# An audio tower on one core: expert choice started two tiles ahead of its routing, gate weights spread by DMA, expert weights prepared during attention

## The chip, the cores and the metric

The kernel runs on one core of one Trainium2 chip. The metric is the time of one execution on the device in microseconds (us). The engines are TensorE (PE; its weight loads are PEld), VectorE (DVE), ScalarE (ACT), GpSimd (POOL) and SyncE (SP), whose queue SPq issues the DMAs.

## What is computed

The program is a chain of five stages over 16 samples of 256 tokens, 4096 tokens of 128 channels in all. The stages concerned are the last three. Cut to what matters, the reference says:

```python
# expert choice: 8 experts, each takes its 1024 most probable tokens
probs = softmax(x_flat @ Wr, axis=0)
vals, idx = top_k(probs.T, 1024)
h = gelu(einsum(x_flat[idx], W1) + b1)               # 128 -> 512
weighted = vals[..., None] * (einsum(h, W2) + b2)    # 512 -> 128
output = zeros.at[idx].add(weighted)
# attention: 8 heads of 64, mixed by th1 before and th2 after the softmax
# experts: 64 experts of 64 hidden channels, top 6 per token, and one shared of 256
comb = softmax of the 6 largest of (x @ w_gate.T), zero elsewhere
y = (silu(x @ w1[e]) * (x @ w3[e])) @ w2[e]
out = sum_e comb[:, e] * y_e + silu(x @ w_sg.T) * (x @ w_su.T) @ w_sd.T
```

Each stage reads a layer norm of the running sum and adds its result to it.

## The kernel before, in words

A residual R (tokens on partitions) and its normalised transpose XT (channels on partitions) stay in SBUF through the whole program. Every stage is a block with one program per engine; the order on each engine is written out by hand, and semaphores join them. Tokens go in tiles of TOK = 512, so there are TILES = 8 tiles; attention goes by the 16 samples.

**Expert choice** (`expert_choice_stage`) does not gather. Every expert computes every token and a weight that is zero for tokens not chosen multiplies its output. The weights come from a search on DVE for the 1024th largest probability of each expert: 30 rounds (BITS), each a compare with a count (L1528), a matmul on PE that sums the counts (L1401), and an update (L1531, L1534). Between the rounds PE runs one step of `early` each: three matmuls in single-pass fp32 of the hidden layer (`hid`, L1372 to L1374, high and low halves of weights and tokens) and, from the second expert on, one fp32 matmul of the output layer (`out`, L1385). Thirty-two steps are one tile. ACT applies gelu (L1480) and keeps tile 0's outputs in `u` (`keep_out`, L1470). When the weights `wt` are known (L1553), SP stores them in DRAM and loads them back spread over all 128 partitions, 2 MB a tile (`load`, L1289), into two buffers `wb`. Then DVE multiplies and adds tile 0 from `u` (L1565, L1578) and all later tiles straight from PSUM (L1567). While PE works at tile T, it turns tile T-1's sum (`turn`, L1413, after expert 1) and its layer norm (`back`, L1421, after expert 4); in between DVE runs `resid` (L1583), `stats` and `apply` (L582), and POOL the reciprocal root. `out` of expert g waits until the part of expert g-2 is out of its PSUM buffer.

**Attention** (`attention_stage`) runs 16 samples of 8 groups each. POOL has one multiply per group there (`scale_mix`, L1724), a copy and a bias row per sample and the root (L575).

**Experts** (`experts_stage`) packs two experts into a chunk of 128 hidden channels: PAIRS = 32 chunks and 2 shared ones, CH = 34 per tile. For each chunk c, PE does

```python
P1 = w1h*xh + w1l*xh + w1h*xl      # L2187 to L2189, gate half
P3 = w3h*xh + w3l*xh + w3h*xl      # L2196 to L2198, up half
PW = pick * parts                  # L2204, the two experts' weights spread over the channels
PO += w2h*hh + w2l*hh + w2h*hl     # L2214 to L2216, down
```

and the others: ACT `x_s = silu(P1)` (L2270), DVE `x_hx = x_s * P3` (L2385) and `x_hf = x_hx * PW` (L2393, not for shared chunks), ACT the rounded copy `x_hh` (L2277), POOL the remainder `x_hl = x_hf - x_hh` (L2138). PE issues `up(c + 2)` and then `down(c)`. Beside the chunks each tile computes the next tile's top 6: PE scores (L2163, c = 8), DVE `gate_top` (c = 10), `gate_mask` (c = 12, from L2325), ACT four exponentials with a table load on either side (`gate_exp`, c = 14, L2258), DVE `gate_weights` (c = 16, from L2340), PE `gate_turn` (L2171, c = 18), ACT the copy `x_cf` (L2264), DVE `gate_split` (c = 21). ACT copies the sum out of PO at the tile's end (`copy_sum`, L2282) ahead of the next tile's first `x_hh`. The weights come as 24 pieces of 128x544 (SP, L2113); DVE splits each into a high and a low part (L2370, L2372): two rounds of three pieces ahead of the first chunk, six more within tile 0, one every four chunks.

## Time and profile before

| | us |
|---|---|
| median of 3 runs | 3843.76 (3839.61 to 3846.86) |
| the profiled execution, its own time | 3836.26 |
| its span in the trace | 3834.5 |
| expert choice, from the search's start to its last step | about 1998 to 2481 |
| attention | about 2488 to 3101 |
| experts | about 3102 to 3834 |

The trace is of one execution. Times in it count from the span's start. A group row gives what an operation's busy time was and how long its engine sat idle ahead of it, and for whom. Ends of matmuls are modelled, so that starts are the better measure of their pace.

### The profile page before, as it was taken

Reading aid. Unit: us, or ns where it says so; the run is one execution under the profiler, and the core shown is the slowest. Engines: PE = TensorE matmul, PEld = TensorE weight load, DVE = VectorE, ACT = ScalarE, POOL = GpSimd, SP = SyncE. Lnnn points to the kernel's source line nnn. Section 1 sums busy time; section 2 is a strip of 40 time slices with the busy share of each in tenths; the row PEclk is TensorE's granted clock in tenths of the full one; section 3 lists DMA queues with packets and bytes.
Section 4 is the critical chain, followed back from the end, with each engine's and each line's share of the span. In section 5 each row is a group of like instructions: output and inputs, shape, how many; then the busy total and the mean of one; then the engine's idle time right before and its main releaser. Section 6 shows DMA issues by size and latency. Waiting matters only on the chain. (4 is left out here: it accounts for less than half of the span.)

```text
span 3834.5 us, 43838 instructions
## 1 busy us (share of the span) xinstructions
PE 3381.5 (88%) x12415; PEld 1808.2 (47%) x12415; DVE 2354.0 (61%) x3903; ACT 1717.6 (45%) x2989; POOL 1925.0 (50%) x1461
## 2 busy tenths in 40 slices
PE   8788886499899999999868999899999968999999
PEld 3334443233233333333334555455655546777777
DVE  1688887388787888788844222244444456666665
ACT  0355553355445545544423444344444434554544
POOL 0698885378777877777740000011111124555555
PEclk9899998698888899888869999899999989999999
DMA  1000000111111111111113122000000010000000
GB/s 28 0 9 5 8 4 0 68 67 55 56 45 67 55 55 57 53 55 55 45 46 68 27 39 44 16 1 1 0 0 0 1 54 21 4 4 4 4 4 6
DMA packets 31286, 108.15 MB, mean 28 GB/s; under 512 B 4568, under 2 KB 9304, under 8 KB 22576
## 3 DMA queue, kind: packets, MB, share of 16 engines
q1 hardware_dynamic: 31152, 106.52, 9.3%
q8 instruction: 66, 1.08, 0.1%
q14 instruction: 68, 0.56, 0.0%
HBM read 103.75 MB, written 2.75 MB: 28 GB/s over the span
## 5 line engine op out<-in xcount | busy, mean ns | idle before, releaser
L787 POOL TENSOR_TENSOR hc<-hs,Cs 128x1024 f32<-128x1024 f32 x256 | 616.6, 2415 | 272.8 <-DVE hs L1136 165.0
L884 PE MATMUL PY<-hc,ident 128*128 128x512 f32 x1024 | 577.3, 692 | 86.2 <-POOL hc L787 81.1
L1136 DVE TENSOR_TENSOR_SCAN hs<-dA,dbx 128x1024 f32<-128x1024 f32 x256 | 585.4, 2287 | 28.2 <-ACT dA L1031 4.6
L2138 POOL TENSOR_TENSOR x_hl<-x_hf,x_hh 128x512 fp32r<-128x512 f32 x272 | 350.9, 1291 | 359.7 <-ACT x_hh L2277 359.1
L1031 ACT ACTIVATE dA<-dl,negA 128x510 f32<-128x510 f32 x512 | 334.5, 710 | 319.0 <-DVE hs L1136 278.9
L1127 DVE TENSOR_TENSOR dbx<-du,Bb 128x1024 f32<-128x1024 f32 x256 | 314.6, 1229 | 155.9 <-PE Bb L876 135.3
L884 PEld LDWEIGHTS PY<-hc,ident 128*128 128x128 f32 x1024 | 202.6, 213 | 419.1 <-issue 256.6
L876 PE MATMUL Bb<-x,eye_s 16*128 16x512 f32 x512 | 318.4, 704 | 9.2 <-DVE dbx L1127 9.2
L1724 POOL TENSOR_TENSOR mixn<-mix,ri 128x256 f32<-128x256 f32 x128 | 79.0, 617 | 474.6 <-DVE ri L1973 474.6
L2385 DVE TENSOR_TENSOR x_hx<-x_s,xP 128x512 f32<-128x512 f32 x256 | 175.7, 686 | 222.2 <-PE xP L2198 169.5
L2270 ACT ACTIVATE x_s<-xP 128x512 f32<-128x512 f32 x272 | 162.2, 596 | 293.2 <-PE xP L2189 292.5
L1480 ACT ACTIVATE hb<-ePH,e_b 128x512 f32<-128x512 f32 x256 | 175.4, 688 | 226.2 <-PE ePH L1374 225.4
L1385 PE MATMUL ePO<-hb,e_w 128*128 128x512 f32 x512 | 234.4, 594 | 0.0
L573 POOL TENSOR_TENSOR eve<-emv,eeps 128x4 f32<-128x4 f32 x8 | 1.6, 199 | 449.2 <-DVE emv L564 449.2
L1903 ACT ACTIVATE ex<-aPL,nm 128x256 f32<-128x256 f32 x256 | 118.9, 469 | 177.2 <-DVE nm L1967 161.3
L876 PEld LDWEIGHTS Bb<-x,eye_s 16*128 16x128 f32 x512 | 82.3, 200 | 238.5 <-issue 178.6
L2277 ACT ACTIVATE x_hh<-x_hf 128x512 fp32r<-128x512 f32 x272 | 169.9, 625 | 52.1 <-DVE x_hf L2393 50.4
L265 PE MATMUL PO<-g,w 128*128 128x512 f32 x384 | 185.9, 622 | 3.6 <-ACT g L367 3.0
L1567 DVE SCALAR_TENSOR_TENSOR part<-ePO,e_b,wb 128x512 f32<-128x512 f32 x49 | 36.8, 751 | 247.0 <-PE ePO L1385 247.0
L2393 DVE TENSOR_TENSOR x_hf<-x_hx,xPW 128x512 f32<-128x512 f32 x256 | 176.0, 687 | 11.2 <-POOL x_hl L2138 2.1
L256 PE MATMUL PH<-y,w 128*128 128x512 f32 x384 | 178.0, 600 | 0.9 <-ACT y L349 0.9
L367 ACT ACTIVATE g<-PH,b 128x512 f32<-128x512 f32 x192 | 117.9, 685 | 113.6 <-PE PH L256 113.6
(279 smaller groups left out, 6887.8 us busy)
## 6 DMA issues: line engine op xcount, KB each, us to landing
Cs<-state_out_rows SPq DMA_DIRECT2D x64, 1024.0 KB, 4.7
wb<-token_weights SPq DMA_DIRECT2D x8, 2048.0 KB, 15.1
x_raw<-in_x_w SPq DMA_DIRECT2D x24, 272.0 KB, 2.8
w<-in_tok_w SPq DMA_DIRECT2D x16, 192.0 KB, 2.5
wb<-in_e_w SPq DMA_DIRECT2D x1, 2048.0 KB, 7.6
e_w<-in_e_w SPq DMA_DIRECT2D x1, 2048.0 KB, 13.2
out<-R SPq DMA_DIRECT2D x8, 256.0 KB, 2.0
xin<-in_x SPq DMA_DIRECT2D x1, 1280.0 KB
```

The source lines that it names most:

```text
L256: mm = nc.tensor.matmul(PH[:, f, :], w1[wi][:, f * P:(f + 1) * P], y[t % 2][:, :], start=True, stop=True)
L265: mm = nc.tensor.matmul(PO[:, :], w2[wi][:, f, :], g[t % 2][:, f, :], start=(f == 0), stop=(f == FC - 1))
L787: nc.gpsimd.tensor_tensor(hc[n % NHC][:, :, :], hs[n % NHS][:, :, :], c_row, ALU.mult).then_inc(s["hc_ready"], 1)
L876: nc.tensor.matmul(Bb[n % 2][:, :], eye[:, n:n + 1].to_broadcast([S, P]), x40[d][0:S, :], start=True, stop=True).then_inc(s["bcast_done"], 1)
L884: nc.tensor.matmul(PY[c][:, :], ident[:, :], hc[n % NHC][:, c, :], start=(n == 0), stop=(n == S - 1)).then_inc(s["y_step"], 1)
L1031: ins = nc.scalar.activation(dst[:, :, lo:lo + L - 1], src[:, :, lo:lo + L - 1], ACT.Exp, scale=negA[:, d, c, n:n + 1])
L1127: nc.vector.tensor_tensor(dbx[:, :, :], du[d][:, :, :], Bb[n % 2][:, :].unsqueeze(1).to_broadcast([P, CH, TOK]), ALU.mult).then_inc(s["dbx ...
L1136: nc.vector.tensor_tensor_scan(order(d, flat(hs[n % NHS])), order(d, flat(dA[d][n % NDA])), order(d, flat(dbx)), 0.0, ALU.mult, ALU.add).t ...
L1385: mm = nc.tensor.matmul(PO[i][:, :], w2[:, e, f, :], hb[i][:, f, :], start=(f == 0), stop=(f == FC - 1))
L2138: nc.gpsimd.tensor_tensor(hl[c % 2][:, :], hf[c % 2][:, :], hh[c % 2][:, :], ALU.subtract).then_inc(s["hidden_split"], 1)
L2385: nc.vector.tensor_tensor(dst[c % 2][:, :], s1[c % 2][:, :], P3[c % 2][:, :], ALU.mult).then_inc(s["product_done" if c < PAIRS else "hidde ...
L2393: nc.vector.tensor_tensor(hf[c % 2][:, :], hx[c % 2][:, :], PW[c % 2][:, :], ALU.mult).then_inc(s["hidden_ready"], 1)
```

## The change

Expert choice: `early` takes three steps per two rounds of the search and runs over two tiles (64 steps, 16 outputs kept in `u`). Tile 0's weights get a buffer of their own; DVE weighs tiles 0 and 1 within the loop over tile 2 (`ahead`, two experts of them per expert of tile 2). PE's turns and backs of tiles 0 to 2 move into tiles 2 and 3. `split_x` of POOL moves with them. The loops over tiles are written out on PE, DVE and POOL. Attention: the first two expert weights arrive as 16 pieces of 128x544, and POOL splits one in each sample. Experts: DVE's splits of those two go; the matmul PW, the array `pick` and `gate_split` go. Instead SP stores `x_cf` in DRAM and loads it back spread over 64 partitions at a time into a ring of four buffers W, four chunks in each; POOL multiplies silu by it (`weigh`); DVE's `product` takes that times P3 into `hf`, which now lies in PSUM; and DVE also does `hidden_low`, which was POOL's. PE runs the gate half three chunks ahead. The diff, cut to its core:

```diff
@@ expert_choice_stage @@
+    AHEAD = 2 * E
...
+        junk = wt
+        wb0 = m.sb("wb_first", [P, E, TOK])
-        u = m.sb("e_u", [P, E, TOK])
+        u = m.sb("e_u", [P, AHEAD, TOK])
...
+            load(0, wb0, "wb_first_loaded")
             sp.wait_ge(s["w_split"], E)
-            load(0, 0)
-            load(1, 1)
-            with sp.Fori(1, TILES // 2) as q:
+            load(2, wb[0], "wb_loaded0")
+            load(1, wb[1], "wb_loaded1")
+            sp.wait_ge(s["part0_ready"], 2 * E)
+            load(3, wb[1], "wb_loaded1")
+            with sp.Fori(2, TILES // 2) as q:
                 for i in range(2):
-                    sp.wait_ge(s["part_ready"], E * (2 * q + i - 1))
-                    load(2 * q + i, i)
+                    sp.wait_ge(s["part_ready"], E * (2 * q + i - 3))
+                    load(2 * q + i, wb[i], f"wb_loaded{i}")
...
                 if i < BITS:
-                    early(i)
+                    for step in range(3 * i // 2, 3 * (i + 1) // 2):
+                        early(step)
...
-            for step in range(BITS, E * FC):
+            for step in range(3 * BITS // 2, AHEAD * FC):
                 early(step)
...
+                turns, backs = {1: T - 1}, {4: T - 1}
+                if T == 2:
+                    turns, backs = {5: 0}, {}
+                if T == 3:
+                    turns, backs = {1: 1, 4: 2}, {0: 0, 4: 1, 7: 2}
...
-                    if isinstance(T, int) and 1 <= T * E + e <= E:
+                    if isinstance(T, int) and 1 <= T * E + e <= AHEAD:
                         keep_out(T * E + e - 1)
...
+            def ahead(T, e):
...
+                w = wb0 if T == 0 else wb[1]
+                nc.vector.tensor_tensor(u[:, g, :], u[:, g, :], w[:, e, :], ALU.mult).then_inc(s["part0_ready"], 1)
...
+                    nc.vector.tensor_tensor(u[:, T * E, :], u[:, T * E, :], u[:, g, :], ALU.add).then_inc(s["acc0_step"], 1)
...
+                    if T == 2:
+                        ahead(e // 4, 2 * e % E)
+                        ahead(e // 4, 2 * e % E + 1)
+                    if T == 2 and e == 6:
+                        resid(0)
+                        stats(0)
+                    if T == 2 and e == 7:
+                        apply(0)
@@ attention_stage @@
+        raw = [m.sb(f"araw{i}", [P, PIECE]) for i in range(2)]
...
+            for k in range(B):
+                if k >= 2:
+                    sp.wait_ge(s["up_split"], k - 1)
+                sp.dma_start(raw[k % 2][:, :], a["x_up"][:, k * PIECE:(k + 1) * PIECE]
+                             ).then_inc(s[f"raw_loaded{k % 2}"], 16)
...
+            def split_up(b, i, loaded):
...
+                nc.gpsimd.tensor_copy(up_high[:, piece], raw[i][:, :]).then_inc(s["up_highs"], 1)
+                pool.wait_ge(s["up_highs"], b + 1)
+                nc.gpsimd.tensor_tensor(up_low[:, piece], raw[i][:, :], up_high[:, piece], ALU.subtract
...
+                    if g == 2:
+                        split_up(b, i, b // 2 + 1 if isinstance(b, int) else pair[0] + 1)
@@ experts_stage @@
+    RING, PER = 4, 4
+    FILLS = PAIRS // PER
...
+        W = [m.sb(f"x_W{i}", [P, PER, TOK]) for i in range(RING)]
...
+        sw = [m.sb(f"x_sw{i}", [P, TOK]) for i in range(2)]
...
-        PW = [m.ps(f"xPW{i}", [P, TOK]) for i in range(2)]
+        hf = [m.ps(f"xhf{i}", [P, TOK]) for i in range(2)]
...
+            def piece(k):
+                if k >= 2:
+                    sp.wait_ge(s["w_split"], k - 1)
+                sp.dma_start(raw[k % 2][:, :], a["x_w2"][:, k * PIECE:(k + 1) * PIECE]
...
+            def rows(T):
+
+                sp.wait_ge(s["comb_copied"], T + 1)
+                if T >= 2:
+                    sp.wait_ge(s["weighted"], PAIRS * (T - 1))
+                sp.dma_start(gate_dram[T % 2, :, :], cf[:, :]).then_inc(s["rows_stored"], 16)
+                sp.wait_ge(s["rows_stored"], 16 * (T + 1))
+
+            def fill(T, q):
+                if T > 0 or q >= RING:
+                    sp.wait_ge(s["weighted"], PAIRS * T + PER * (q - RING + 1))
+                for half in range(2):
+                    first = 2 * PER * q + half
+                    sp.dma_start(W[q % RING][half * INTER:(half + 1) * INTER, :, :],
+                                 gate_dram[T % 2, first:first + 2 * PER - 1:2, :].partition_broadcast(INTER)
+                                 ).then_inc(s[f"W_loaded{q % RING}"], 16)
...
+            piece(0)
+            piece(1)
+            rows(0)
+            for q in range(RING):
+                fill(0, q)
+            for k in range(2, PIECES):
+                piece(k)
+                if k - 2 + RING < FILLS:
+                    fill(0, k - 2 + RING)
+            for T in range(1, TILES):
+                rows(T)
+                for q in range(FILLS):
+                    fill(T, q)
+                    if q == 5:
+                        store(T - 1)
...
-            def hidden_low(T, c):
+            def weigh(T, c):
                 g = CH * T + c
-                pool.wait_ge(s["hidden_high"], g + 1)
-                nc.gpsimd.tensor_tensor(hl[c % 2][:, :], hf[c % 2][:, :], hh[c % 2][:, :], ALU.subtract
-                                        ).then_inc(s["hidden_split"], 1)
+                pool.wait_ge(s["silu_done"], g + 1)
...
+                nc.gpsimd.tensor_tensor(sw[c % 2][:, :], s1[c % 2][:, :], W[c // PER % RING][:, c % PER, :], ALU.mult
+                                        ).then_inc(s["weighted"], 1)
...
-                    mm = nc.tensor.matmul(PW[c % 2][:, :], pk, parts[i][:, :], start=True, stop=True)
...
                 for c in range(CH):
+                    if c + 3 < CH:
+                        gate_half(T, i, c + 3)
...
                     if c + 2 < CH:
-                        up(T, i, c + 2)
+                        up_half(T, i, c + 2)
...
+                    hidden_high(T, c)
+                    if c + 2 < CH:
+                        silu(T, c + 2)
...
             def unit(T, i, has_next, has_prev):
                 for c in range(CH):
-                    product(T, c)
-                    if c < PAIRS:
-                        weigh(T, c)
+                    hidden_low(T, c)
+                    if c + 1 < CH:
+                        product(T, c + 1)
...
```

## Rows read from the trace of the kernel before

**Rows 1.** Stretches: us, then each engine's busy us (count), PE clock, DMA share, GB/s
```profile
2080.70:2094.40 13.70, 0.07 (x2) 0.04 (x1) 9.83 (x15) 0.00 (x0) 0.00 (x0) 0.65 0.89 182
...
2488.40:3102.00 613.60, 572.00 (x4448) 354.14 (x4448) 266.38 (x576) 278.21 (x801) 109.68 (x194) 0.99 0.00 0
...
3125.00:3234.90 109.90, 91.42 (x347) 69.15 (x348) 77.19 (x132) 41.34 (x74) 45.06 (x35) 0.91 0.15 39
...
3320.50:3405.40 84.90, 80.62 (x352) 64.28 (x351) 53.69 (x99) 42.37 (x76) 45.67 (x36) 1.00 0.01 4
```

**Rows 2.** The line that ends each tile of experts: count, ns, first and last start
```profile
L2282 ACT ACTIVATE x_ro<-xPO x8: 597/599/601, 3234.3 to 3829.2; 128x512 f32<-128x512 f32 x8
```

**Rows 3.** Timeline of PE, experts, one chunk: start us, us, engine, line, operation
```profile
3421.30 0.39 PE L2187 MATMUL xP<-x_xh,x_w1h 128*128 128x512 f32 x1
...
3423.62 0.40 PE L2187 MATMUL xP<-x_xh,x_w1h 128*128 128x512 f32 x1
```

**Rows 4.** Waits of PE in expert choice: us in total, times, longest
```profile
PE ePB L1421 <- DVE eln L582: 23.3, 8, 4.8
```

**Rows 5.** Timeline of DVE: the first product after the search
```profile
2084.09 0.69 DVE L1565 TENSOR_TENSOR acc<-e_u,wb 128x512 f32<-128x512 f32 x1 [16.91 <-DMA wb<-token_weights]
```

**Rows 6.** Timeline of PE: one round of the search, then two experts without it
```profile
2057.92 0.38 PE L1401 MATMUL ePT<-cnt,same 128*128 128x1 f32 x2
2058.17 0.47 PE L1372 MATMUL ePH<-e_xh,e_w1h 128*128 128x512 f32 x1
...
2059.98 0.38 PE L1401 MATMUL ePT<-cnt,same 128*128 128x1 f32 x2
...
2070.92 3.60 PE L1385 MATMUL ePO<-hb,e_w 128*128 128x512 f32 x8
...
2077.13 3.60 PE L1385 MATMUL ePO<-hb,e_w 128*128 128x512 f32 x8
```

**Rows 7.** Timeline of PE after the wait for the weights
```profile
2096.13 0.63 PE L1374 MATMUL ePH<-e_xl,e_w1h 128*128 128x512 f32 x1
```

**Rows 8.** DMA issues: out<-in, count, KB each, median us to landing; landing of wb
```profile
Cs<-state_out_rows SPq DMA_DIRECT2D x64, 1024.0 KB, 4.7
wb<-token_weights SPq DMA_DIRECT2D x8, 2048.0 KB, 15.1
...
DMA to landing us min/median/max: 14.9/15.1/25.2
```

**Rows 9.** Groups of POOL in one tile of experts: busy us, mean ns | idle before
```profile
L2138 POOL TENSOR_TENSOR x_hl<-x_hf,x_hh 128x512 fp32r<-128x512 f32 x34 | 43.9, 1290 | 40.0 <-ACT x_hh L2277 39.9
```

**Rows 10.** Timeline of DVE and ACT, experts: product, next product, rounded copy
```profile
3352.45 0.69 DVE L2393 TENSOR_TENSOR x_hf<-x_hx,xPW 128x512 f32<-128x512 f32 x1
3353.06 0.68 DVE L2385 TENSOR_TENSOR x_hx<-x_s,xP 128x512 f32<-128x512 f32 x1
...
3353.25 0.63 ACT L2277 ACTIVATE x_hh<-x_hf 128x512 fp32r<-128x512 f32 x1 [1.14 <-DVE x_hf L2393]
```

**Rows 11.** Timeline of DVE and ACT: first and following lines of the top-6 groups
```profile
3348.99 0.41 DVE L2325 TENSOR_SCALAR x_nmx<-x_top 128x4 f32<-128x4 f32 x1
...
3351.74 0.67 DVE L2385 TENSOR_TENSOR x_hx<-x_s,xP 128x512 f32<-128x512 f32 x1
...
3360.85 0.58 DVE L2340 SCALAR_TENSOR_TENSOR x_mask<-x_ex,x_mask 128x64 f32<-128x64 f32 x1
...
3363.51 0.68 DVE L2385 TENSOR_TENSOR x_hx<-x_s,xP 128x512 f32<-128x512 f32 x1
...
3355.22 1.28 ACT L2258 ACT_TABLE_LOAD   x1
...
3357.60 1.28 ACT L2270 ACT_TABLE_LOAD   x1
```

**Rows 12.** Timeline of ACT and DVE: first gate rows; a weight split beside POOL
```profile
3111.80 0.59 ACT L2264 ACTIVATE x_cf<-xPX 64x512 f32<-64x512 f32 x1 [3.12 <-PE xPX L2171]
...
3125.20 1.76 DVE L2372 TENSOR_TENSOR x_w1l<-x_raw,x_w1h 128x544 fp32r<-128x544 f32 x1
```

More of the change, by code:

```diff
@@ L1264, in expert_choice_stage, with sum_of @@
         block = ctx.enter_context(nc.Block())
-        def drive(eng, unit, tail):
-            for T in range(2):
-                unit(T, T > 0)
-            with eng.Fori(2, TILES) as T:
-                unit(T, True)
-            tail(TILES - 1)
+        def sum_of(T):
+            if isinstance(T, int) and T < 2:
+                return u[:, T * E, :]
+            if isinstance(T, int) and T == 3:
+                return u[:, 1, :]
+            return acc[:, :]
         @block.sync
@@ L1430, in unit @@
                         out(g - 1, (e - 1) % E, (e + 1) % 2, f)
-                    if has_prev and e == 1:
-                        turn(T - 1)
-                    if has_prev and e == 4:
-                        back(T - 1)
+                    if e in backs:
+                        back(backs[e])
+                    if e in turns:
+                        turn(turns[e])
             def tail(T):
@@ L1440, in tail @@
                 back(T)
-            unit(1, 1, True)
-            with pe.Fori(1, TILES // 2) as q:
-                for i in range(2):
-                    unit(2 * q + i, i, True)
+            for T in range(2, TILES):
+                unit(T, T % 2)
             tail(TILES - 1)
@@ L1486, in store, with unit @@
                 nc.scalar.activation(XT[:, bass.ds(T * TOK, TOK)], PB[:, :], ACT.Copy).then_inc(s["x_stored"], 1)
-            def unit(T, has_prev):
+            def unit(T):
+                stores = {5: T - 1}
+                if isinstance(T, int) and T < 3:
+                    stores = {}
+                if isinstance(T, int) and T == 3:
+                    stores = {1: 0, 5: 1, 7: 2}
                 for e in range(E):
                     gelu(T * E + e, e, e % 2)
-                    if isinstance(T, int) and 1 <= T * E + e <= E:
+                    if isinstance(T, int) and 1 <= T * E + e <= AHEAD:
                         keep_out(T * E + e - 1)
-                    if has_prev and e == 4:
-                        store(T - 1)
-            drive(act, unit, store)
+                    if e in stores:
+                        store(stores[e])
+            for T in range(4):
+                unit(T)
+            with act.Fori(4, TILES) as T:
+                unit(T)
+            store(TILES - 1)
         @block.vector
@@ L2119, in _ @@
+            store(TILES - 1)
             sp.wait_ge(s["stored"], 16 * TILES)
```

297 lines of the change are left out of this document (151 added, 146 removed).

## Prediction, made before the changed kernel was built or run

> **What bounds the kernel now.** I read the stretches first [rows 1]. PE is 88 to 96% busy in every long stretch, so time is won by taking matmuls away or by closing the holes between them. Three places have such room. First, PE stands still for 13.7 us after the search. Second, the first tile of experts takes 109.9 us where a later one takes 84.9. Third, the later tiles themselves: x_ro, the end of each tile, comes 8 times from 3234.3 to 3829.2 [rows 2], so 595/7 = 85.0 us a tile. One chunk starts 2.32 us after the other [rows 3] and holds ten matmuls, 0.232 us each and back to back. A tile is 32 x 2.32 + 2 x 2.09 = 78.4 us of them and 6.6 us of scores, turns and waits.
>
> **Expert choice.**
> - *The hole.* PE has run out of steps and waits for DVE, and DVE for the weights: 16.91 us from the search's end to the first product [rows 5], of which a 2 MB load takes 15.1 [rows 8], the store 1.8. With tile 1's 32 steps also ahead of the routing, 19 steps are left when the search ends. A step costs 6.21/4 = 1.55 us, by the spacing of two experts [rows 6], so 29 us of work cover the 17. Gain 13.6. After the hole PE came back at the lower clock: 0.63 us a matmul [rows 7] and some 0.43 apart, where rows 3 show 0.23; eight such are 1.6 us, saved too.
> - *The search.* A round takes 2.06 us (2057.92 to 2059.98) and its matmul 0.25 [rows 6]. With one step PE does 1.80 in it and rests 0.26, since DVE's chain sets the round. With two it does 0.25 + 3.10 = 3.35, and PE sets it. Two rounds were 4.12 plus a third step later, 5.67 in all; they become 5.41. Fifteen pairs: gain 3.9.
> - *The backs.* PE waits for the layer norm 8 times, 23.3 us, 2.9 each [rows 4], and restarts cold. Tiles 1 and 2 get their norm long before PE asks. Tile 0's is asked for right after the first output of tile 3, while DVE still has two experts of `ahead` (four operations of about 0.66) before `apply`: 2.9 + 2.7 = 5.6. Net 8.7 - 5.6 = 3.1, and one cold restart fewer, about 1: gain 4.
> - *Work put on DVE.* `ahead` adds some 2.6 us to each expert of tile 2, 1.4 + 2.6 = 4.0 against PE's 6.2: hidden, for nothing. If it weren't, PE would wait for PSUM buffers by the difference.
> - *The next thing late.* Load 3 is issued only when `ahead` is done with wb[1], 4 us into PE's wait for back(0), and takes 15.1 us. PE needs its first product two buffers later, some 23 us after the last output of tile 2, as it has stood 5.6 us itself. Nothing; 3 us if the load is slower.
>
> Sum of expert choice: 13.6 + 1.6 + 3.9 + 4 = 23 us.
>
> **Attention.** Two POOL operations of 544 columns per sample, at 1.29 us for a subtraction of 512 [rows 9] and half that for a cast: 2.1 us. POOL works 110 of 614 us there [rows 1], about 4 us idle between two of its multiplies, and the split stands behind one whose successor is due a group later. Zero; 16 x 2.1 = 33 us if it lands on PE's path each time.
>
> **Experts, a later tile.** Nine matmuls instead of ten: 9 x 0.232 = 2.09 us a chunk, if PE still bounds it. But a new loop runs through DVE: product, rounded copy on ACT, hidden_low on DVE, next product. It costs 0.69 + 0.11 to ACT (3353.14 to 3353.25) + 0.60 + 0.06 back + 0.61 between two independent DVE starts [rows 10] = 2.07. Both loops are the same, so neither has slack for the other; I take 2.10. From below 2.09 is fixed by the matmuls; from above I take the 2.32 of now [rows 3], since no row shows DVE writing to PSUM, nor ACT and DVE chained so; 2.10 because each piece of it has its row. POOL's multiply is 1.29 [rows 9] in 2.10, hidden.
>
> What DVE or ACT does beside now delays that loop, less the 0.85 us in which DVE waits for ACT. gate_mask 2.75 (3348.99 to 3351.74) gives 1.9; gate_weights 2.66 gives 1.8; the table load with the exponentials 2.38 on ACT, less its 0.9 idle, 1.5, and the second load 0.3 more [rows 11]; gate_top 0.3 and the copy of the sum 0.8, both estimates from operations of 0.4 to 0.7 us. Sum 6.6. PE's scores and turns, 2.5 us, fit into these holes. Tile: 34 x 2.10 + 6.6 = 78.0. Gain 7.0, seven times: 49 us. Its bounds are 75 (2.09, and half of the delays caught up) and 85 (2.32).
>
> **The fills.** Each tile loads 8 fills of 1 MB. The nearest row is wb, also rows of 2 KB spread over partitions: two loads, 4.19 MB, land 25.2 us after the issue, so 12.6 each, 166 GB/s, and 2.5 us fixed [rows 8]. A fill is 6.3 us and four chunks are 8.4: hidden, if the rate holds. Cs, 1 MB in 4.7 us [rows 8] with 8 KB in a piece, is the other end: 2.2 without the fixed part.
>
> **Experts, tile 0.** `x_cf` is there at 3112.4 [rows 12]; store 1.8, first fill 6.3 + 2.5: 3123.0. Multiply, product, copy, remainder: the first down at about 3126.8. SP has queued four fills ahead of piece 2 of the down weights, and DVE's `split_piece(2)` stands behind product 2, at 3129.5. Four fills and the piece land at 3114.2 + 2.5 + 25.2 + 1.7 = 3143.6. DVE stands 14 us, and the whole chain with it. Pieces 4 to 6 are each queued behind a fill that waits for POOL: about 2 us each. Then 31 chunks at 2.10, five splits of 1.2 net (the subtraction alone takes up to 1.76 us beside POOL [rows 12], less the 0.85), 5.5 of delays, 6 of those waits and 1.5 to the end: 3144.8 + 65.1 + 6 + 5.5 + 6 + 1.5 = 3229 against 3234.3 [rows 2]. Gain 5, where the splits taken out of DVE's 77.2 us there [rows 1] would promise 25.
>
> **A rule against the wb row.** The fills go to 64 partitions each, where wb [rows 8] went to 128 at 166 GB/s. The Trainium skill, page "SBUF — State Buffer", section "Door 1: The DMA port swizzle (why `[64,N]` ≈ `[32,N]`)", says that 64 partitions reach only 8 of 16 ports, 196 GB/s measured, and that two such transfers serialize. By it a fill takes an estimated 5.3 us, and the sum would win some 4 us of tile 0's stall. No run here shows it yet. If the limit of the wb row shrinks with the partitions as well, that is rival 3.
>
> **The sum.** 23 + 0 + 49 + 5 = 77 us. The array `pick` and its ACT copy go for nothing, as PE waited there for the weight pieces. Against the profiled execution's own 3836.3 that is 3759; the median shown is 7.5 us above it, so 3843.8 - 77 = 3767. Range of this case: 3745 to 3790.
>
> **Rivals.**
> 1. *Fills at the pace of Cs.* Then piece 2 lands near 3128 and all of tile 0's stalls go: 14 + 6 more, 3747. For it: 512 KB per transfer. Against: 2 KB pieces. Chance 0.15.
> 2. *The chunk stays at 2.32*, as PSUM writes or wake-ups make the DVE loop longer. Tiles gain nothing, tile 0 loses 31 x 0.22 - 5 = 2: 3843.8 - 23 + 2 = 3823. Against it: every piece has a row. 0.12.
> 3. *Slower: the fills set the pace.* If 64 partitions halve the 166 GB/s, a fill takes 12.6 us, a tile 101: 7 x 16 = 112 lost, and some 50 in tile 0, 23 gained: near 3980. It shows as POOL waiting for W at every fourth chunk. It turns slower than before where a tile passes 88 us, 8.39 MB in 88: below 95 GB/s. Against: the copies come from one row of HBM, which 16 engines read whatever the partitions. 0.09.
> 4. *The splits land in attention*: 33 us, 3800. Against: POOL idle there. 0.06.
> 5. *The tiles ahead don't do what they say*: PE's hole comes back as a wait for load 3 or for tile 0's norm: 3790. 0.08.
> 6. The forecast: 0.50.
>
> **How the numbers follow.** Cases 1, 4, 5, 6 and most of 2 are faster: 0.89. Same (within 0.2%, 8 us, about what a measurement of this kernel can tell from no change) 0.02, from the end of 2; slower 0.09, from 3. The range leaves out case 3 and little else: low 3725, with fast fills and tiles of 75; high 3823, case 2.
>
> **What would show it.** PE: no hole of over 6 us after the search, and 5 to 6 us before back(0). L2204's matmuls gone and chunks 2.1 apart; DVE's product and hidden_low alternating, each waiting for ACT. DVE's longest wait in experts for a piece of x_w2, about 14 us near the stage's start. Tiles of 78. Attention within 3 us of 613. I am wrong if POOL waits for W in later tiles, or if chunks stand 2.3 apart.

## The result, and the profile after

| | before | after |
|---|---|---|
| median of the runs side by side, us | 3841.69 (3829.51 to 3846.86) | 3713.08 (3711.81 to 3736.96) |
| ratio, 95% interval | | 0.9682 (0.9643 to 0.9721) |
| the profiled execution, its own time / span | 3836.26 / 3834.5 | 3736.96 / 3735.0 |
| the predicted time and range | | 3767.0, 3725.0 to 3823.0 |

The kernel became 128.6 us faster where I forecast 77, and 3713.08 lies below the range. Two later groups of runs of the same two kernels gave ratios of 0.9726 (0.966 to 0.9792) and 0.9755 (0.9716 to 0.9794), so the first group shows the change at its largest. A ratio with an interval is estimated from the runs side by side, the fast ones alone, and can differ by some tenths of a per cent from the quotient of the two medians.

The stages tell more than the total. The beginnings and ends of the stages after, by the matmuls of the search, the first of attention, the scores, and the line that ends each tile of experts (count, ns, first and last start):

```profile
L1406 PE MATMUL ePT<-cnt,same x62: 166/250/373, 2002.4 to 2083.9; 128*128 128x1 f32 x62
...
L1827 PE MATMUL aPQ<-XT,wqkv x256: 379/379/764, 2464.5 to 3014.0; 128*128 x96, 128*128 128x256 f32 x32
...
L2274 PE MATMUL xPX<-x_wg,x_xb x64: 218/275/474, 3079.3 to 3601.9; 128*128 128x64 f32 x64
...
L2390 ACT ACTIVATE x_raw<-xPO x8: 597/597/600, 3189.9 to 3729.9; 128x512 f32<-128x512 f32 x8
```

The last line answers to [rows 2]: (3729.9 - 3189.9)/7 = 77.1 us a tile. The other three boundaries in the kernel before:

```profile
L1401 PE MATMUL ePT<-cnt,same x62: 165/271/373, 1999.7 to 2063.9; 128*128 128x1 f32 x62
...
L1750 PE MATMUL aPQ<-XT,wqkv x256: 379/379/767, 2488.5 to 3038.1; 128*128 x96, 128*128 128x256 f32 x32
...
L2163 PE MATMUL xPX<-x_wg,x_xb x64: 217/275/476, 3104.1 to 3687.7; 128*128 128x64 f32 x64
```

The same boundaries for both kernels, as lengths in us:

| stretch | before | after | gain | forecast |
|---|---|---|---|---|
| expert choice, from the search's first matmul to attention's | 488.8 | 462.1 | 26.7 | 23 |
| attention, to the first scores | 615.6 | 614.8 | 0.8 | 0 |
| tile 0 of experts, from the scores to its sum | 130.2 | 110.6 | 19.6 | 5 |
| seven later tiles | 594.9 | 540.0 | 54.9 | 49 |
| from there to the end | 5.3 | 5.1 | 0.2 | 0 |
| changed stages in all | 1834.8 | 1732.6 | 102.2 | 77 |

So 102 us come from the changed stages. The two traces as wholes differ by 99.5, because the search begins 2.7 us later in the trace of after. The medians differ by 128.6; the 26 us between are in no changed stage of either trace (below, the first experiment and the last section).

The stretches of after, beside [rows 1]: attention, tile 0 from the scores, and one later tile (us, then each engine's busy us and count in the order PE, PEld, DVE, ACT, POOL, then PE clock, DMA share, GB/s):

```profile
2464.50:3079.30 614.80, 571.66 (x4448) 353.99 (x4448) 266.79 (x577) 278.20 (x801) 141.28 (x227) 0.99 0.03 7
3079.30:3189.90 110.60, 89.23 (x346) 68.80 (x347) 66.20 (x144) 45.11 (x84) 46.88 (x37) 0.87 0.60 137
3320.00:3397.10 77.10, 72.96 (x320) 57.91 (x319) 51.10 (x99) 41.58 (x76) 42.19 (x35) 1.00 0.49 112
```

POOL took the 32 us of splits in attention (109.68 in [rows 1], 141.28 now) and the stage is no longer for it. In a later tile PE has 32 matmuls fewer and is still busy 73.0 of 77.1 us; the DMA queues, idle before, are half busy, for the gate rows.

The loop that I predicted is there. DVE and ACT in tile 0, while it runs undisturbed:

```profile
3126.47 0.69 DVE L2488 TENSOR_TENSOR x_hl<-xhf,x_hh 128x512 fp32r<-128x512 f32 x1 [0.75 <-ACT x_hh L2385]
...
3127.08 0.69 DVE L2482 TENSOR_TENSOR xhf<-x_sw,xP 128x512 f32<-128x512 f32 x1
...
3127.88 0.60 ACT L2385 ACTIVATE x_hh<-xhf 128x512 fp32r<-128x512 f32 x1 [0.95 <-DVE xhf L2482]
...
3128.51 0.69 DVE L2488 TENSOR_TENSOR x_hl<-xhf,x_hh 128x512 fp32r<-128x512 f32 x1 [0.75 <-ACT x_hh L2385]
```

Remainder to product 0.61, product to copy 0.80, copy to next remainder 0.63: one turn is 2.04 us. I had 2.07 from [rows 10], and took 2.10. DVE writing to PSUM costs what it costs in SBUF: 0.69 us.

In expert choice PE's wait of 13.6 us after the search is gone. The waits of PE for DVE's sum before (us in total, times, longest), and then both of its waits after, the norm's beside [rows 4]:

```profile
PE ePT L1413 <- DVE acc L1578: 15.2, 2, 13.6
```

```profile
PE ePB L1433 <- DVE eln L582: 22.3, 6, 7.0
...
PE ePT L1425 <- DVE acc L1614: 1.6, 1, 1.6
```

The 1.6 us that are left come at the last tile's end, and the kernel before had them too.

In tile 0 the wait for piece 2 of the down weights is there, DVE's only one for a DMA, 9.25 us long:

```profile
3098.26 0.69 DVE L2482 TENSOR_TENSOR xhf<-x_sw,xP 128x512 f32<-128x512 f32 x1 [10.28 <-POOL x_sw L2248]
...
3112.25 0.44 DVE L2468 CAST x_w2h<-x_raw 128x544 fp32r<-128x544 f32 x1 [9.25 <-DMA x_raw<-in_x_w]
3113.97 0.69 DVE L2482 TENSOR_TENSOR xhf<-x_sw,xP 128x512 f32<-128x512 f32 x1
```

### The profile page after: what moved, and what is told of

Read it like the earlier page. It is cut to its first block and busy times, and to the rows that moved or that the text cites. A ratio compares the mean times of both kernels' runs of the same rounds, so it can differ in the third digit from the quotient of the medians.

```text
span 3735.0 us, 42817 instructions
## 1 busy us (share of the span) xinstructions
PE 3309.7 (89%) x12159; PEld 1753.2 (47%) x12159; DVE 2313.9 (62%) x3871; ACT 1709.3 (46%) x2996; POOL 1936.4 (52%) x1477
## 3 DMA queue, kind: packets, MB, share of 16 engines
q1 hardware_dynamic: 66464, 174.65, 17.3%
## 5 line engine op out<-in xcount | busy, mean ns | idle before, releaser
L2248 POOL TENSOR_TENSOR x_sw<-x_s,x_W 128x512 f32<-128x512 f32 x256 | 330.9, 1294 | 298.3 <-ACT x_s L2378 281.5
L2488 DVE TENSOR_TENSOR x_hl<-xhf,x_hh 128x512 fp32r<-128x512 f32 x272 | 187.8, 690 | 201.2 <-ACT x_hh L2385 201.2
L2385 ACT ACTIVATE x_hh<-xhf 128x512 fp32r<-128x512 f32 x272 | 162.5, 597 | 289.4 <-DVE xhf L2482 284.5
L2482 DVE TENSOR_TENSOR xhf<-x_sw,xP 128x512 f32<-128x512 f32 x256 | 175.6, 686 | 13.4 <-POOL x_sw L2248 12.3
L483 DVE SCALAR_TENSOR_TENSOR cv<-HP,dww,cv 128x512 f32<-128x512 f32 x192 | 155.1, 808 | 9.2 <-DVE cv L483 2.1
L1864 PE MATMUL aPA<-mixn,ex 128*128 128x128 f32 x1024 | 139.6, 279 | 23.1 <-DVE aT L2057 21.6
```

The lines of the kernel that those rows point to most:

```text
L2248: nc.gpsimd.tensor_tensor(sw[c % 2][:, :], s1[c % 2][:, :], W[c // PER % RING][:, c % PER, :], ALU.mult).then_inc(s["weighted"], 1)
L2385: nc.scalar.activation(hh[c % 2][:, :], hf[c % 2][:, :], ACT.Copy).then_inc(s["hidden_high"], 1)
L2482: nc.vector.tensor_tensor(hf[c % 2][:, :], gated[c % 2][:, :], P3[c % 2][:, :], ALU.mult).then_inc(s["hidden_ready"], 1)
L2488: nc.vector.tensor_tensor(hl[c % 2][:, :], hf[c % 2][:, :], hh[c % 2][:, :], ALU.subtract).then_inc(s["hidden_split"], 1)
```

## The experiments

In all of them I read the length of stages in the trace first, and the medians second: the unchanged stages put up to 44 us of scatter on a total.

**The changed kernel again, and the two halves of the change.** Three kernels of one group. The first is the changed kernel without an edit.

> The changed kernel once more. Its first trace took 3737 us and its other runs 3712 to 3714, while the traces of before and after differ by 102 us from the search's start on. Theory 1: the 25 us between its runs lie in the two unchanged stages, ahead of 2000 us in the trace (the search then starts near 1980 in a run of 3712 and near 2002 in one of 3737), and from the search's start to the end it is 1732 us in either. Rival: the unchanged stages take the same and the experts or expert choice are 25 us shorter in most runs than in that trace.

Measured: 3724.59 us (3707.05 to 3765.39), ratio 0.9726. In its trace the stretches are 462.3, 614.6, 110.4, 540.1: from the search to the end 1732.5 us, against 1732.6 in the first trace. The changed stages repeat to a tenth of a microsecond (a third trace, below, lies 2.4 us above them) while the search begins at 1988.5 instead of 2002.4. The scatter of these two is ahead of it.

The second keeps the change in expert choice alone; attention and experts are those of before:

```diff
@@ attention_stage @@
-                    if g == 2:
-                        split_up(b, i, b // 2 + 1 if isinstance(b, int) else pair[0] + 1)
@@ experts_stage, PE, DVE @@
-                        gate_half(T, i, c + 3)
+                    mm = nc.tensor.matmul(PW[c % 2][:, :], pk, parts[i][:, :], start=True, stop=True)
-                    hidden_low(T, c)
...
```

> The kernel before with the changed expert choice alone. By my steps, and by the traces (search's start to attention's start 26.7 us shorter), it gains 23 to 27 us, ratio near 0.994. Rival: its gain comes in part from what the later stages do, then under 15 us alone. If the unchanged stages move with any change of the program, the total moves by more than the stage does.

The third is the other half: attention and experts as changed, expert choice of before.

```diff
@@ expert_choice_stage @@
-    AHEAD = 2 * E
-                    for step in range(3 * i // 2, 3 * (i + 1) // 2):
-                        early(step)
+                    early(i)
-                    if T == 2:
-                        ahead(e // 4, 2 * e % E)
...
```

> The changed kernel with the expert choice of before: attention and experts changed alone. By the traces 55 us in seven later tiles and 20 in the first: 75 us below the kernel before, ratio near 0.980, and about 25 us above the changed kernel. If the parts do not add up, something outside the changed stages moved.

The line that ends each tile, in the trace of the expert choice alone and in that of the other half:

```profile
L2330 ACT ACTIVATE x_ro<-xPO x8: 597/599/601, 3203.4 to 3801.9; 128x512 f32<-128x512 f32 x8
```

```profile
L2342 ACT ACTIVATE x_raw<-xPO x8: 597/597/600, 3204.7 to 3746.6; 128x512 f32<-128x512 f32 x8
```

| from the search to the end | us | against before |
|---|---|---|
| before | 1834.8 | |
| expert choice alone | 1812.0 | -22.8 |
| attention and experts alone | 1761.7 | -73.1 |
| both | 1732.6, 1732.5 | -102.2, -102.3 |

Expert choice alone is 462.0 us long, as in the whole change; the 4 us missing in its total are later tiles of 85.5 instead of 85.0. Of the other half, 541.9 us are the seven tiles and 111.7 tile 0. The parts add up to 95.9 of the 102.2. The medians beside 3813.56 of before are 3805.26 (ratio 0.9963, 0.9931 to 0.9994) and 3748.98 (0.9813, 0.9758 to 0.9869): 8 and 65 us, less than the 23 and 73 of the traces. The scatter ahead of the search is as large as that.

**The down pieces ahead of the fills.** Is tile 0's wait one of order on the queue, as I had it?

```diff
@@ experts_stage, SP @@
             rows(0)
+            piece(2)
+            piece(3)
             for q in range(RING):
                 fill(0, q)
             for k in range(2, PIECES):
-                piece(k)
+                if k > 3:
+                    piece(k)
```

> The changed kernel with pieces 2 and 3 of the down weights issued ahead of the first four fills. Theory: VectorE's wait of 9.3 us for piece 2 is the fills queued ahead of it; it goes, the first fill lands about 1.5 us later, and tile 0 and the whole are about 8 us shorter. Rival: the wait only hides another (the first fills or TensorE set tile 0 anyway), and the gain is under 2 us.

Measured: tile 0 from the scores 103.6 us instead of 110.6; the rest stays (461.8, 614.7, 540.1). No wait of DVE for a piece is left. POOL's wait for its first fill grew:

```profile
POOL x_sw L2251 <- DMA x_W<-gate_rows: 19.4, 1, 19.4
```

from 16.8. Of the 9.25 us, 2.6 went back to the first fill; 6.7 are left, and 7.0 were won. The wait was one of order. The medians (3726.39, ratio 0.9752) can't show 7 us.

**What sets the pace of the fills.** Three kernels vary the two properties in which a fill, `wb` and `Cs` of [rows 8] differ: the partitions that a transfer reaches, and the bytes in a piece. They move the same bytes; which expert's row lands where is changed, as their expectations say.

```diff
@@ fill: 128 partitions, pieces of 2 KB @@
-                    first = 2 * PER * q + half
-                    sp.dma_start(W[q % RING][half * INTER:(half + 1) * INTER, :, :],
-                                 gate_dram[T % 2, first:first + 2 * PER - 1:2, :].partition_broadcast(INTER)
+                    first = 2 * PER * q + PER * half
+                    sp.dma_start(W[q % RING][:, 2 * half:2 * half + 2, :],
+                                 gate_dram[T % 2, first:first + 3:2, :].partition_broadcast(P)
@@ fill: 64 partitions, pieces of 8 KB @@
-                                 gate_dram[T % 2, first:first + 2 * PER - 1:2, :].partition_broadcast(INTER)
+                                 gate_dram[T % 2, first:first + PER, :].partition_broadcast(INTER)
@@ fill: 128 partitions, pieces of 4 KB @@
+                                 gate_dram[T % 2, first:first + 2, :].partition_broadcast(P)
```

> This kernel loads every fill as two transfers to all 128 partitions and two of the four slots of W (instead of 64 partitions and four slots), with the same 2 KB pieces, the same 512 KB and the same number of pieces. So half of the hidden channels are weighed by the wrong expert's row: this kernel changes what is computed, not how much. In the changed kernel the eight fills at the head of tile 0 went at 208 GB/s on average over their 24 us, and DVE stood 9.3 us for piece 2 behind them. Theory A, the reach of 64 partitions sets the rate: with 128 partitions the rate rises well over 220 GB/s, the wait for piece 2 falls under 3 us, and the stretch from the first scores to the end of tile 0 (110.6 us) shrinks by 7 to 12 us. Theory B, the 2 KB pieces or their source set it: the rate stays at 200 to 220 GB/s, the wait at 9 and the stretch within 2 us. Theory C, the 166 GB/s of the wb row belong to any spread over 128 partitions: the rate falls to about 166, the wait grows to 14 and the stretch by 5 us.

> This kernel takes four neighbouring rows for each half of a fill, so that a piece is 8 KB instead of 2 KB, still on 64 partitions and 512 KB a transfer. The rows are those of other experts: what is computed changes, not how much. Theory A, 64 partitions set the rate: about 220 GB/s at most as before, the wait of DVE for piece 2 stays within 2 us of 9.3, the stretch from first scores to the end of tile 0 within 2 us of 110.6. Theory B, the piece size sets it (Cs moved 1 MB in 4.7 us with 8 KB pieces): the rate goes well over 220 GB/s, the wait under 3 us, the stretch 7 to 12 us shorter.

> Both at once: 128 partitions, and two neighbouring rows per piece, so 4 KB. The rows are those of other experts in part. Theory A (partitions alone): as with 128 partitions and 2 KB pieces, no further gain from the piece. Theory B (pieces alone): between 220 GB/s and twice that, whatever happens in the kernel with 128 partitions and 2 KB. If both limits act one behind the other: only this kernel of the three passes 250 GB/s, and here alone is the wait for piece 2 gone.

The stretch in which the first fills are under way, in the changed kernel, then in these three (columns as above; the last three are PE clock, DMA share and GB/s):

```profile
3098.00:3112.00 14.00, 7.92 (x21) 5.72 (x21) 3.28 (x5) 3.26 (x6) 5.84 (x6) 0.74 1.07 227
```

```profile
3070.00:3081.00 11.00, 6.67 (x21) 4.62 (x20) 4.11 (x7) 2.76 (x6) 4.40 (x4) 0.81 1.04 312
```

```profile
3095.00:3109.00 14.00, 7.89 (x21) 5.67 (x21) 3.28 (x5) 3.26 (x6) 5.73 (x6) 0.74 1.02 224
```

```profile
3075.00:3086.00 11.00, 6.84 (x21) 4.78 (x21) 3.66 (x6) 2.96 (x6) 4.49 (x5) 0.81 1.01 299
```

| | GB/s | median us to landing | DVE waits for piece 2 | tile 0 from the scores |
|---|---|---|---|---|
| changed kernel, 64 partitions, 2 KB | 227 | 6.5 | 9.3 | 110.6 |
| 64 partitions, 8 KB | 224 | 6.4 | 10.0 | 111.9 |
| 128 partitions, 2 KB | 312 | 4.9 | 6.0 | 106.3 |
| 128 partitions, 4 KB | 299 | 4.8 | 6.2 | 106.3 |

Theory A holds in its cause: the partitions set the rate, and the piece, from 2 to 8 KB, changes nothing. Its size was too large: 312 GB/s leave a wait of 6 us, and 4.3 us are won instead of 7 to 12, because piece 2 still stands behind all four fills. The unedited experts come in two lengths: tile 0 took 110.4 and 110.6 us where the seven later tiles took 540.0 and 540.1, and 111.7 and 112.0 where they took 541.9 and 541.7. Both kernels with 128 partitions have later tiles of 541.6, so that the better measure of what they win is 5.4 to 5.7 us. What makes the two lengths is not known. Theory C falls: 166 GB/s is nothing that 128 partitions and 2 KB pieces must cost. What held `wb` to 166 stays open; its pattern was not varied (its size was, see the load in two halves).

**One matmul less in a chunk.** Both loops of a later tile, PE's and DVE's, were forecast at the same length. Which one bounds it?

```diff
@@ down @@
-                nc.tensor.matmul(PO[:, :], w2l[:, cols], hh[c % 2][:, :], start=False, stop=False)
```

> This kernel leaves the low half of the down weights out (w2l times hh), so that a chunk has eight matmuls instead of nine: 8 x 0.232 = 1.86 us on PE. Theory A, PE's nine matmuls bound a later tile of 77.1 us and the DVE and ACT loop of 2.04 is hidden: the tile falls by 34 x 0.23 = 7.9 to about 69 us. Theory B, as I predicted, both loops stand at the same length, so taking one matmul away leaves the DVE loop at 2.04 to 2.10: the tile falls by 34 x 0.05 = 1.7 at most, to 75.4 to 77 us, and PE's busy time in it by 6 us or more, with PE waiting for x_hl instead.

```profile
L2389 ACT ACTIVATE x_raw<-xPO x8: 597/598/601, 3160.9 to 3692.7; 128x512 f32<-128x512 f32 x8
```

```profile
ACT x_hh L2384 <- DVE xhf L2481: 230.4, 214, 3.2
...
DVE x_hl L2487 <- ACT x_hh L2384: 172.6, 213, 2.9
...
PE xPO L2317 <- DVE x_hl L2487: 37.2, 26, 2.3
```

A tile takes (3692.7 - 3160.9)/7 = 76.0 us instead of 77.1, where 34 matmuls of 0.232 are 7.9 us: 6.8 of them are lost to the loop through DVE and ACT. Theory B holds for the tile: with PE's loop at 1.86 us, the loop through DVE and ACT still keeps it at 76.0, and of the 77.1 PE's ninth matmul makes 1.1. What it said of PE came out in part. PE's matmuls waited for x_hl 37 us instead of 25 in all seven tiles, and the weight loads ahead of the down matmuls stood 96.6 us in 169 gaps instead of 35.1 in 26; but PE's busy time fell only from 73.3 to 70.2 us a tile (513.03 in 540.0 us, and 487.97 in 528.0), not by 6 or more. The ends of matmuls are modelled, so busy time is a weak measure of that.

**The turn from tile 2 to tile 3 of expert choice.** On PE, the norm of tile 0 is asked for one expert later, with the down pieces first as above.

```diff
@@ expert_choice_stage, PE, tile 3 @@
-                    turns, backs = {1: 1, 4: 2}, {0: 0, 4: 1, 7: 2}
+                    turns, backs = {1: 1, 4: 2}, {1: 0, 4: 1, 7: 2}
```

> Two moves: pieces 2 and 3 of the down weights ahead of the first fills (as in the kernel with the pieces first, where the stretch from the first scores to the end of tile 0 went from 110.6 to 103.6 us), and on PE the norm of tile 0, back(0), one expert later in tile 3, where the changed kernel stood 7.0 us for it. Theory A, the wait was only for DVE's norm of tile 0: an expert of 6.2 us then lies ahead of it, the wait falls to 1 us or less, and the stretch from the search's start to attention goes from 462.1 to 455 to 457 us. Theory B, the next thing late takes its place: load 3 is issued no earlier, the first product of tile 3 is asked for 6 us sooner than before, and PE stands for its PSUM buffer instead: 459 to 462 us. From the search's start to the end of the span: 1732.6 us in the changed kernel, 1725.3 with the pieces first, 1719 by A, 1722 to 1725 by B.

PE's waits there, and DVE's first product of tile 3:

```profile
PE ePB L1433 <- DVE eln L582: 16.1, 6, 4.9
...
PE ePO L1390 <- DVE e_u L1603: 3.8, 1, 3.8
```

```profile
2154.17 0.75 DVE L1603 SCALAR_TENSOR_TENSOR e_u<-ePO,e_b,wb 128x512 f32<-128x512 f32 x1 [13.00 <-DMA wb<-token_weights]
```

The wait of 7.0 us for the norm fell to 0.8 and one of 3.8 us for the PSUM buffer took its place; PE came back from it at the lower clock (eight matmuls of `out` in 6.57 us where others take 3.60). The stretch is 461.8 us, as without the edit: theory B. (In nine traces with the expert choice of the change as it is, the stretch took 460.5 to 464.0 us.) That product starts 187.7 us after the search's start here and 188.1 with the pieces first alone. So load 3 seems to bound the turn, with the wait for the norm in its shadow; the next experiment tests it. From the search to the end: 1725.5. The median is 3710.02 (ratio 0.9699, 0.9654 to 0.9744).

**Load 3 in two halves,** on top of that, and beside it the changed kernel once more on the same chip.

```diff
@@ expert_choice_stage, SP @@
-            sp.wait_ge(s["part0_ready"], 2 * E)
-            load(3, wb[1], "wb_loaded1")
+            half = E // 2
+            w3 = w_dram[:, 3 * TOK:4 * TOK]
+            sp.wait_ge(s["part0_ready"], E + half)
+            sp.dma_start(wb[1][:, :half, :], w3[:half, :].partition_broadcast(P)).then_inc(s["half_loaded"], 16)
+            sp.wait_ge(s["part0_ready"], 2 * E)
+            sp.dma_start(wb[1][:, half:, :], w3[half:, :].partition_broadcast(P)).then_inc(s["wb_loaded1"], 16)
```

> As the kernel named best, with load 3 in two halves of 1 MB: the first four experts' weights are loaded when DVE has taken tile 1's first four experts (12 of 16 products of ahead), the other four when it has taken all. In best the first product of tile 3 waited 13.0 us for the whole load, and PE stood 3.8 us for its PSUM buffer behind it. Theory A, that load is what bounds the turn from tile 2 to tile 3: its first half lands before the product is asked for or a few us after, PE's wait for e_u goes, and with it the lower clock after the wait; the stretch from the search's start to attention falls from 461.8 to 455 to 458 us, and the search's start to the end of the span from 1725.5 to 1719 to 1722 us. Theory B, something else holds the stage (no change in the stretch, 461 to 462 us), as when the wait for the norm of tile 0 was taken away in best.

> The changed kernel again, on the chip and in the rounds of best_half. From the search's start to the end of the span I expect 1732.5 us within 1.5 us, as in both its traces so far. The start of the search, which lay between 1966.5 and 2010.6 us in ten traces of the same first two stages, should differ from that by 6 us for each embedding group (14 matmuls of L228) that runs at 12.15 us instead of 6.18 us in the first 120 us. Of the medians: best_half below this kernel by 7 to 14 us if nothing but the changed stages counts.

With the halves, the first product of tile 3 waits for no load; it starts 176.7 us after the search's start instead of 187.7, and PE's wait for its PSUM buffer is gone:

```profile
2152.96 0.74 DVE L1609 SCALAR_TENSOR_TENSOR e_u<-ePO,e_b,wb 128x512 f32<-128x512 f32 x1
```

Expert choice took 457.3 us: theory A, at the upper part of its range. The first half, 1 MB, moved at 150 GB/s (2138.5 to 2144.0 us), so that the size of 2 MB is not what holds `wb` down. The whole from search to end is 1724.0, two more than expected, as tile 0 took 105.1 us and the tiles 77.4 in this trace. The changed kernel beside it took 460.5, 615.6, 112.0 and 541.7, 1734.9 in all, so it does not repeat to 1.5 us as I had said; a difference of 2.4 is within its spread. Its search began at 1981.6, 20.8 us ahead of that in the first trace, where three groups of L228 less at the slow pace should have given 18. Against the 460.5 to 464.0 us of the expert choice without the halves, they gain 3 to 7 us there. The medians are 3706.02 (3702.20 to 3734.15) and 3721.18 (3715.32 to 3743.25), ratios to before 0.9715 (0.9675 to 0.9755) and 0.9755 (0.9716 to 0.9794). The version with three edits (pieces first, norm later, load in halves) is 10.9 us shorter in the trace than the change; the intervals overlap, so the medians agree with it and don't prove it.

**Fills to 128 partitions with the right rows.** A transfer to 128 partitions needs two rows side by side for each half of them, so the rows are stored in another order:

```diff
@@ experts_stage, SP, on top of the norm one expert later @@
-                sp.dma_start(gate_dram[T % 2, :, :], cf[:, :]).then_inc(s["rows_stored"], 16)
+                for side in range(2):
+                    sp.dma_start(gate_dram[T % 2, :, :].rearrange("(a side k) t -> side a k t", side=2, k=2)[side, :, :, :],
+                                 cf[side:64:2, :]).then_inc(s["rows_stored"], 16)
...
+                    rows4 = gate_dram[T % 2, first:first + PER, :].rearrange("(side k) t -> side (k t)", side=2)
+                    sp.dma_start(W[q % RING][:, 2 * half:2 * half + 2, :].rearrange("p k t -> p (k t)"),
+                                 rows4.unsqueeze(1).broadcast_to((2, INTER, 2 * TOK))
```

> As the kernel named best, and the fills to all 128 partitions with the right rows: SP stores the gate rows in DRAM in another order, in two DMAs, so that each half of a fill is two rows of 2 KB side by side for each half of the partitions (4 KB pieces, 128 partitions, 512 KB). Nothing is left out. In the kernels with wrong rows on 128 partitions the first fill was waited for 15.1 to 15.3 us instead of 16.8, and the fills landed in 4.8 to 4.9 us instead of 6.5. Theory A: the stretch from the first scores to the end of tile 0 falls from 103.6 to 100 to 102 us, as the first fill lands earlier and nothing else waited for DMAs there; the later tiles stay at 77.1 to 77.4. Theory B, the second store and its wait of about 2 us take it back: 103 to 105 us.

Measured: 4414.3 us, ratio 1.1528 (1.1476 to 1.1579), neither theory. One later tile of this kernel, the line that ends the tiles, and what POOL waits for in the stage:

```profile
3300.00:3462.00 162.00, 90.84 (x315) 67.21 (x314) 52.75 (x99) 42.10 (x76) 42.00 (x34) 0.77 0.13 54
```

```profile
L2396 ACT ACTIVATE x_raw<-xPO x8: 597/597/599, 3273.4 to 4408.6; 128x512 f32<-128x512 f32 x8
```

```profile
POOL x_sw L2254 <- DMA x_W<-gate_rows: 792.9, 58, 18.5
```

The DMA share is 0.13, two of sixteen engines, at 54 GB/s, where the kernel with 4 KB pieces on 128 partitions moved 299. The pattern of its source has an outermost dimension of two (the sides); those of the other fills have 64 or 128. It looks as if a transfer is dealt out to the engines by its outermost dimension; that is argued from the share and the patterns and not shown, since no run varied the dimension alone (the rows' order and their store changed with it). What the kernel does show is rival 3 at work: 8.39 MB at 54 GB/s are 155 us, and a tile took (4408.6 - 3273.4)/7 = 162.2 with POOL waiting for W. When the fills set the pace, a tile costs their time.

## Why the prediction was wrong

The direction was right (chance of faster 0.89), and so was the case; the time was not, by 54 us, and lay 12 below the range. Two steps failed. Tile 0 of experts was sized at a gain of 5 us and gave 19.6, mostly because the fills went at 227 GB/s and not at 166. And the stages ahead of the search had no term at all: they are left to account for more than half of the miss, some 28 us, and without them the time would have stayed inside the range. Against the stages, point by point:

- **Expert choice, 23 forecast, 26.7 measured.** The hole went as said: PE's wait of 13.6 us for DVE's sum, which lay behind the load, is gone. The search grew from 64.2 to 81.5 us (first to last matmul of a round), 17.3 for the 15 steps that it takes in; at 1.55 us a step these are 23.3 us of work, so 6.0 are won where I had 3.9. The backs: 23.3 us in 8 waits became 22.3 in 6, with 7.0 for tile 0 where I had 5.6. Three of DVE's last operations of `ahead` ran 1.09, 0.98 and 1.75 us instead of 0.69 there, while POOL was at work beside them (no run varied that). So the backs gave 1 us and not 3.1. Hole, search and backs make 20.6 of the 26.7. I had 2.6 for restarts at the lower clock; 6.1 are left for them and for what I did not see. The profile says the same in another way: with as many matmuls in the stretch (1409), PE's idle time fell from 49.3 to 34.3 us and its busy time from 439.5 to 427.8, at a mean granted clock of 0.95 instead of 0.93.
- **The next thing late: load 3.** I costed it at nothing, 3 us if the load were slower. In the changed kernel it does cost nothing by itself, because PE's wait for the norm covers it. Taking that wait away turned it into the bound.
- **Attention, 0 forecast, 0.8 gained.** POOL's 32 us are hidden; the 0.8 is within the spread of the changed stage, 614.6 to 615.6 us in the traces of the changed kernel. Rival 4 is out.
- **A later tile, 78.0 forecast, 77.1 to 77.4 measured.** The turn of 2.04 instead of 2.10 would give 34 x 0.06 = 2.0 us; what comes on top is then 77.1 - 34 x 2.04 = 7.7 instead of 6.6, of which 1.1 goes with PE's ninth matmul. Neither loop has much slack for the other, as said: with a PE loop of 1.86 a tile still takes 76.0. Rival 2 is out.
- **Tile 0, 5 forecast, 19.6 measured.** This term of the sum was mis-sized. From the scores (3104.1 before) my 3229 is 124.9 us; 110.6 were measured. I took the fills at 166 GB/s, from [rows 8], for four fills and the piece, and added 2 us for each of three later pieces behind a fill. They went at 227 GB/s. (The two numbers that I took from the row do not fit it together, either: 12.6 us a load and 2.5 fixed put the second of two loads at 27.7 us, where the row has 25.2.) The four fills and piece 2 landed 22.8 us after the issue, where my sum had 29.4. Piece 2 was there 33.0 us after the scores instead of 39.5, and the product behind it began after 34.7 instead of 40.7: 6.0 us. The later waits did not occur at all, and the turn was 2.04 instead of 2.10: from that product to the tile's end it took 75.9 us instead of 84.2, 8.3 us. The stall itself was where I had put it, and taking it away gave 7.0 us.
- **The rule against the wb row.** It was the better guide. The Trainium skill, page "SBUF — State Buffer", section "Door 1: The DMA port swizzle (why `[64,N]` ≈ `[32,N]`)", gives 196 GB/s to 64 partitions. The trace agrees in kind and exceeds it a little: 224 to 227 GB/s with pieces of 2 and 8 KB, 299 to 312 with 128 partitions. (That two such transfers serialize, which I cited with it, stands in that page's section "Can I just issue two DMAs to hit both halves?"; the trace agrees, as the two halves of a fill in turn did not add up to more than 227.) I had set the rule beside the sum at 4 us and left the 6 us of the later waits in the sum, though the same rate decides them. Rival 1, the pace of Cs, is out with 64 partitions.
- **Rivals 3 and 5.** The fills did not set the pace, and in no later tile does POOL wait for W. My reason against rival 3, that 16 engines read whatever the partitions, held for 64 and 128 of them, and failed for the pattern of the last experiment, where the DMA share was 0.13. The tiles ahead did what they say.
- **The sum against the median.** By the stages the forecast was short by 25 us: 3.7, 0.8, 14.6, 5.9 and 0.2. With these the same sum would have been 3843.8 - 102.2 = 3741.6, inside the range, and the ratio of that to 3843.8, 0.9734, agrees with the two later groups (0.9726 and 0.9755). The other 28 us of the miss (2 of them the step from 3843.76 to the 3841.69 of the runs side by side) had no term, and they have no place in the changed stages of any trace. What is left is the stages ahead of the search, whose length differs from execution to execution; the times without a trace can't be divided, so that this is what remains, not what was seen. An estimate: the trace of after is of an execution 23.9 us above its median, that of before of one 5.4 below, so that with stages as in the traces the search would begin near 1978 in the median run of after and near 2005 in that of before. Both lie within the 1966.5 to 2010.6 of the 14 traces. It fits that the median of before was 3841.69 there, and 3813.56, 3819.26 and 3814.24 in the others. My range had no term for it; the three runs shown (3839.61 to 3846.86) were too few to see it.

## What to carry to other kernels

A wait that is seen on the trace may lie in the shadow of another: before taking it away, ask when the thing needed right after it arrives (here a load of 2 MB, issued only when its buffer was free). Price a DMA by a row with the same number of partitions and the same pattern, since 64 partitions got 227 GB/s, 128 got 312, and fills with a source pattern whose outermost dimension is two got 54. And judge a change of some per cent by the lengths of the stages it touches, counted from the boundary ahead of it: here they repeated within 2.4 us in three traces, where the starts of the first changed stage lay 44 us apart.

## What the runs showed that I had not expected

**The start of the program scatters the total by some 30 us.** The first groups of PE in the program are 14 fp32 matmuls each (L228). In the trace of the changed kernel, the third, the seventh and the eighth:

```profile
40.94 12.15 PE L228 MATMUL PC<-xin,ew 80*128 80x512 f32 x14
...
96.30 7.04 PE L228 MATMUL PC<-xin,ew 80*128 80x512 f32 x14
104.61 6.18 PE L228 MATMUL PC<-xin,ew 80*128 80x512 f32 x14
```

And in the kernel with fills to 128 partitions, whose code is the same up to there, the third to fifth:

```profile
40.82 12.15 PE L228 MATMUL PC<-xin,ew 80*128 80x512 f32 x14
54.67 7.05 PE L228 MATMUL PC<-xin,ew 80*128 80x512 f32 x14
62.98 6.18 PE L228 MATMUL PC<-xin,ew 80*128 80x512 f32 x14
```

The same 14 matmuls take 12.15 us, then 6.18: half the pace, as at 1.2 instead of 2.4 GHz. Yet the granted clock reads 1.00 in both; here the stretch from 80 to 90 us of the first trace and of the second:

```profile
80.00:90.00 10.00, 10.00 (x18) 4.60 (x17) 2.58 (x12) 1.47 (x2) 1.21 (x2) 1.00 0.00 1
```

```profile
80.00:90.00 10.00, 9.66 (x29) 4.58 (x28) 3.27 (x15) 1.36 (x2) 2.07 (x3) 1.00 0.00 0
```

PE was busy all through the ten microseconds in the first, with 18 matmuls, and had 29 in the second. When the pace doubles differs by execution. Before had it in its eighth group, the changed kernel in the seventh, its repeats in the sixth and the fourth, the kernel with the pieces first in none of the eight. Each slow group puts some 6.6 us on what follows: the first matmul of the second stage (L844) starts at 686.6 to 688.5 us in the seven traces with three slow groups, and at 721.0 in the one with eight; those with five, six and seven lie between, at 698.8, 704.5 to 706.2, and 713.2 to 714.3. The second stage adds a spread of its own, 1279.9 to 1296.2 us. What brings the full pace is not shown, and neither is whether it is a clock that the profile's reading misses.

**DVE pays nothing more for writing to PSUM.** A product of 128x512 that DVE writes to PSUM took 0.69 us, as in SBUF, and ACT read it 0.11 us after its end.
